# A graph network on one core: the second convolution by tiles in ascending order of edge items, with the rest of the layer inside it

**Trace summary.** How to read it: one execution, slowest core, us unless ns; L and a number is a source line. 1 busy time by engine, 2 the same in 40 slices (tenths; PEclk the granted TensorE clock), 3 DMA queues, 4 the chain that set the end, 5 groups by cost and what they waited for, 6 DMA issues and landing times.

```text
span 5696.9 us, 62300 instructions
## 1 busy us (share of the span) xinstructions
PE 3820.2 (67%) x13751; PEld 2799.5 (49%) x13751; DVE 2191.7 (38%) x6067; ACT 1942.1 (34%) x4712; POOL 2835.5 (50%) x2838
## 2 busy tenths in 40 slices
PE   3555557777798799999355555555655555555669
PEld 2333335556587688888233333333433333333458
DVE  6543345666465411111333333323533333323741
ACT  6332332222355322222333333333433333333532
POOL 2666665555400133333466666666266666666013
PEclk6776668998897899999667666666767666666769
DMA  3333336666696344444533333333233333333212
GB/s 103 104 109 103 108 109 187 201 201 200 192 303 228 95 111 111 111 111 102 147 90 92 91 91 92 91 91 91 80 92 91 91 92 90 91 91 92 74 55 33
DMA packets 322754, 660.31 MB, mean 116 GB/s; under 512 B 60683, under 2 KB 143051, under 8 KB 322278
## 3 DMA queue, kind: packets, MB, share of 16 engines
q0 software_dynamic: 148960, 365.25, 22.6%
q1 hardware_dynamic: 173446, 291.08, 16.9%
HBM read 488.94 MB, written 175.00 MB: 117 GB/s over the span
## 4 chain that ended last, share of the span: by engine, by line
PE 23%; issue 14%; another core or an unknown queue 5%; DVE 5%; ACT 2%; DVEq 1%; SPq 1%; DMA 1%; POOL 0%; POOLq 0%; ACTq 0%
PE bank L1947 18%; DVE reg_b L1465 3%; PE bank L1893 2%; PE bank L1905 1%; PE bank L1865 1%; ACT reg_a L847 1%; DVEq L330 1%; ACT reg_a L857 1%; DVE small L918 1%; DVEq L1465 0%; DMA conv_rows<-work 0%; PE bank L1928 0%; DVEq L1463 0%; SPq L579 0%
## 5 line engine op out<-in xcount | busy, mean ns | idle before, releaser
L1947 PE MATMUL bank<-work,reg_a 128*128 x3520 | 1359.9, 537 | 1133.2 <-issue 872.1
L698 POOL DMA_INDIRECT work<-conv_rows,tables x1662 | 1571.9, 946 | 966.1 <-issue 490.7
L1947 PEld LDWEIGHTS bank<-work,reg_a 128*128 128x128 f32 x3520 | 851.4, 263 | 1641.7 <-issue 1518.9
L1465 DVE TENSOR_TENSOR reg_b<-reg_b,bank 128x257 f32 x1760 | 744.1, 423 | 1663.6 <-PE bank L1947 569.9
L658 POOL DMA_INDIRECT messages<-work,small x880 | 886.1, 1007 | 571.4 <-issue 257.8
L1804 PE MATMUL bank<-reg_b,reg_a 128*128 x1760 | 619.3, 490 | 476.5 <-issue 273.7
L857 ACT ACTIVATE reg_a<-reg_a,ones 128x512 f32<-128x512 f32 x440 | 315.8, 718 | 1503.7 <-PE bank L1947 770.5
L768 ACT ACTIVATE work<-bank,tables 128x256 f32<-128x256 f32 x880 | 397.7, 473 | 1015.5 <-PE bank L1804 552.8
L1804 PEld LDWEIGHTS bank<-reg_b,reg_a 128*128 128x128 f32 x1760 | 370.6, 235 | 694.8 <-issue 655.7
L847 ACT ACTIVATE reg_a<-iota,tables 128x128 f32<-128x128 f32 x1760 | 562.6, 391 | 46.0 <-DVEq L1603 13.1
L669 POOL DMA_INDIRECT work<-expert_in_rows,slot_t x112 | 111.7, 997 | 683.8 <-DVEq L1376 392.4
(11 more groups left out here) (386 smaller groups left out, 3956.7 us busy)
## 6 DMA issues: line engine op xcount, KB each, us to landing
reg_b<-messages SPq DMA_DIRECT2D x290, 258.0 KB
reg_a<-in_L_ffn_W_dram SPq DMA_DIRECT2D x56, 1024.0 KB, 4.9
work<-messages SPq DMA_DIRECT2D x128, 258.0 KB, 3.5
reg_a<-item_rows SPq DMA_DIRECT2D x110, 256.0 KB
work<-conv_rows,tables POOLq DMA_INDIRECT x1662
b_rows<-messages SPq DMA_DIRECT2D x96, 258.0 KB
messages<-work,small POOLq DMA_INDIRECT x880
conv_rows<-work SPq DMA_DIRECT2D x14, 896.0 KB, 4.0
```

The costliest lines, as they stand in the source:

```text
L698: g.indirect_dma_start(GC[:, u, 0:D], None, table, bass.IndirectOffsetOnAxis(ap=BSRC[:, b_:b_ + 1], axis=0)).then_inc(z(f"conv_in{u // 4}" ...
L1465: v.tensor_tensor(acc, acc, ps[i % 8][:, 0:D + 1], ALU.add).then_inc(z("conv_add"), 1)
L1947: pe.matmul(ps[i % 8][:, 0:D + 1], OHP[:, i % OHR, :], GCf[:, bass.ds(offs[i % 4], D + 1)], start=True, stop=True).then_inc(z(f"{tag}_mm"), 1)
```

**Starting point.**

| | us |
|---|---|
| time, median of 3 runs (5694.99 to 5703.15) | 5700.52 |
| time of the profiled execution | 5698.54 |
| its span | 5696.9 |
| busy in the span: TensorE / weight loads | 3820.2 / 2799.5 |
| busy in the span: VectorE / ScalarE / GpSimd | 2191.7 / 1942.1 / 2835.5 |
| granted TensorE clock, mean over the span | 0.773 |

**Task.**

```python
# stage 3, on layernorm(x); x = x + result
h = relu(gcn_conv(h, src, dst, W1, b1))
h = gcn_conv(h, src, dst, W2, b2)        # segment_sum(h[src], dst) @ W2 * deg_in**-0.5 + b2
h = layer_norm(h, gamma, beta)
# stage 4, on x4 = layernorm(x); x = x + result
weights = x4 @ wr + br
k = N // 2
idx = top_k(weights, k)[:k - 1]          # the best 3,124 rows
y = (gelu(x4[idx] @ w1 + b1) @ w2 + b2) * weights[idx]
result = zeros_like(x4).at[idx].set(y) + x4
```

**Modification.** The tiles of the second convolution are ordered by their number of items, ascending (the last tile stays last). The source ranks and target ranks are gathered again by item, the residual tiles are loaded again in the new order during the first convolution, and GpSimd gathers once per item into 20 slots, waiting for TensorE directly. One stream of items runs on TensorE, ScalarE and VectorE; at fixed distances behind the item with which a pair of tiles is surely complete stand that pair's product, two norms, score and feed-forward. The feed-forward now runs on all 49 tiles, straight from SBUF. The search and the choice come at the end and only scale the feed-forward row in a last addition, so that the lists of rows, their gathers and the additions by index are gone.

```diff
+    U2 = 20
-        xn4_t = dram("ffn_in_rows", [T * P, D])
...
+        for_tiles = [(2 * j, min(2, T - 2 * j)) for j in range(PAIRS_)]
+        READY = [NI if 2 * j + 2 > T - 1 else (2 * j + 2) * (NBLK + T - 1) // (T - 1) for j in range(PAIRS_)]
...
+        def due(after, i):
+            return [j for j in range(PAIRS_) if READY[j] + after + 10 * (j == LAST_J) == i]
+        AT_TR, AT_MM, AT_SUM, AT_STD5, AT_SCALE5, AT_NORM5, AT_ADD, AT_STD4, AT_SCALE4, AT_NORM4 = 4, 10, 13, 16, 18, 21, 24, 28, 30, 33
+        AT_FTR, AT_XE, AT_F1, AT_GELU, AT_F2, AT_Y = 38, 41, (44, 48, 52, 56), (46, 50, 54, 58), (61, 62, 63, 64), 67
+        TAIL_J = next(j for j in range(PAIRS_) if READY[j] + AT_FTR > NI + 1)
+        END = READY[LAST_J] + AT_NORM4 + 11
...
@@ SyncE
+            def reloads():
+                for r in range(T):
+                    v = table_offsets(SP_, ROW_P[:, r:r + 1], T - 1)
+                    sp.dma_start(X[:, r, :], x2_t[bass.ds(v[0] * P, P), :]).then_inc(z(f"x_in{r // CH}"), 16)
+                    yield
...
-            relays("p2")
-            sp.wait_ge(z("conv_add"), 2 * NI)
...
+            for r in range(0, T - 1, 2):
+                v = table_offsets(SP_, ROW_P[:, r:r + 1], T - 2)
+                sp.wait_ge(z("sum_set"), r + 1)
+                sp.dma_start(out[bass.ds(v[0] * P, P), :], X[:, r, :]).then_inc(z("sum_out"), 16)
...
@@ GpSimd
+            def gathers_by_rank(table):
+                for i in range(NI):
+                    u = i % U2
+                    if i >= U2 and i % 4 == 0:
+                        pool.wait_ge(z("p2_mm"), i - U2 + 4)
+                    g.indirect_dma_start(GC2[:, u, :], None, table,
+                                         bass.IndirectOffsetOnAxis(ap=source_rank(i), axis=0)
+                                         ).then_inc(z(f"conv_in{u // 4}"), 16)
...
-            gathers("p2", conv2_t)
-
-            pool.wait_ge(z("xn4_out"), 16 * NCH)
-            pool.wait_ge(z("sum_out"), 16 * (NCH + 1))
-            network(**FFN)
+            pool.wait_ge(z("conv_add"), NI)
+            gathers_by_rank(conv2_t)
...
@@ ScalarE
+            for i in range(0, END + 16, 4):
+                if i + 4 < NI:
+                    distances2(i + 4)
+                if i < NI:
+                    act.wait_ge(z("conv_dist"), NI + i + 4)
+                    if i >= OHR:
+                        act.wait_ge(z("p2_mm"), i - OHR + 4)
+                    a.activation(OHP[:, i % OHR:i % OHR + 4, :], DIST[:, i % 8:i % 8 + 4, :], ACT.Relu, scale=-1.0,
+                                 bias=ONES[:, 0:1]).then_inc(z("conv_oh"), 4)
+                for p_ in range(i - 15, i - 11):
+                    for j in due(AT_TR + 2, p_):
+                        transposed2(j)
+                    for j in due(AT_STD5, p_):
+                        std2(j, "a", 0, 3 * NCH)
+                    for j in due(AT_NORM5, p_):
+                        normed5(j)
...
+                    for h, at in enumerate(AT_GELU):
+                        for j in due(at, p_):
+                            if j < TAIL_J:
+                                gelu2(j, 2 * h)
...
@@ VectorE
+            for i in range(END):
+                if i < NI:
+                    if i % 4 == 0:
+                        offs2 = table_offsets(DVE_, ROW_R[:, i:i + 4], (T - 1) * (D + 1))
+                    v.wait_ge(z("p2_mm"), i + 1)
+                    if i:
+                        v.wait_ge(z("conv_add"), NI + i)
+                    acc = ACCf[:, bass.ds(offs2[i % 4], D)]
+                    v.tensor_tensor(acc, acc, ps[i % 4][:, 0:D], ALU.add).then_inc(z("conv_add"), 1)
...
+                for j in due(AT_SUM, i):
+                    product2(j)
+                for j in due(AT_SCALE5, i):
+                    scale2(j, 0, "a", 3 * NCH)
+                for j in due(AT_ADD, i):
+                    residual2(j)
+                for j in due(AT_SCALE4, i):
+                    scale2(j, 1, "b", 0, RS1)
+                    score2(j)
+                for j in due(AT_Y, i):
+                    if j < TAIL_J:
+                        result2(j)
...
-            places(PK, 1)
-            invert("ffn", NFT, T, WV)
-            v.wait_ge(z("sum_out"), 16 * (NCH + 1))
-            network(**FFN)
+            for j in range(TAIL_J, PAIRS_):
+                result2(j)
+            v.wait_ge(z("net_y"), NT + PAIRS_)
+            v.wait_ge(z("norm_norm_b"), PAIRS_)
+            for t in range(T):
+                v.scalar_tensor_tensor(X[:, t, :], ACC[:, t, 0:D], WV[:, t:t + 1], X[:, t, :], ALU.mult, ALU.add
+                                       ).then_inc(z("sum_set"), 1)
...
@@ TensorE
+            def forward_units(j, k0):
...
+                for k in (k0, k0 + 1):
+                    for c in range(KC):
+                        ins = pe.matmul(bank_u(j, k0)[:, k % 2 * PP:k % 2 * PP + n * P], fw1s[:, c, k * P:(k + 1) * P], XE2[:, c, 0:n * P],
+                                        start=(c == 0), stop=(c == KC - 1))
+                    ins.then_inc(z("net_mm1"), 1)
...
+            for i in range(END):
...
+                for j in due(AT_TR, i):
+                    turned(j)
+                for j in due(AT_MM, i):
+                    linear2(j)
...
+                for h, at in enumerate(AT_F1):
+                    for j in due(at, i):
+                        if j < TAIL_J:
+                            forward_units(j, 2 * h)
+                for h, at in enumerate(AT_F2):
+                    for j in due(at, i):
+                        if j < TAIL_J:
+                            forward_rows(j, h // 2, h % 2 * (HC // 2))
+                if i < NI:
+                    if i % 4 == 0:
+                        pe.wait_ge(*gathered2(i // 4))
+                        pe.wait_ge(z("conv_oh"), NI + i + 4)
+                    if i >= 4:
+                        pe.wait_ge(z("conv_add"), NI + i - 3)
+                    pe.matmul(ps[i % 4][:, 0:D], OHP[:, i % OHR, :], GC2[:, i % U2, :], start=True, stop=True
+                              ).then_inc(z("p2_mm"), 1)
```

More of the change, by code:

```diff
@@ L139, in gnn_program @@
         BRB = sb("brb", [P, NE + 1])
[L140 removed]
+        rows = sb("rows", [1, NIP + 2 * NPR + NI + NI // 4 + NB4 + T], I16)
         etab = sb("etab", [1, NT + 4], I32)
@@ L173, in gnn_program @@
                                ((NIP + 2 * NPR, NI), (NIP + 2 * NPR + NI, NI // 4), (NIP + 2 * NPR + NI + NI // 4, NB4)))
+        at = NIP + 2 * NPR + NI + NI // 4 + NB4
+        ROW_R, ROW_P = rows[0:1, NIP:2 * NIP], rows[0:1, at:at + T]
+        assert NIP <= 2 * NPR
         def carve(start, *sizes):
@@ L199, in gnn_program @@
         GC = GCf.rearrange("p (u w) -> p u w", w=D + 1)
+        GC2 = work[:, 0:U2 * D].rearrange("p (u w) -> p u w", w=D)
+        assert U2 * D >= 9 * T * NE + 4 * T and U2 * D + 4 * D <= WORK
+        XT2 = work[:, U2 * D:U2 * D + 2 * D]
+        XE2 = work[:, U2 * D + 2 * D:U2 * D + 4 * D].rearrange("p (c n) -> p c n", c=KC)
+        HT2 = B2B[:, 0:HC * PP].rearrange("p (c n) -> p c n", c=HC)
         BOHP = [BOH8[:, k * 246:(k + 1) * 246].bitcast(BF16)[:, 0:10 * T].rearrange("p (j t) -> p j t", t=T) for k in range(2)]
@@ L437, in gathered, with bank_f, bank_u, in_rank @@
             each = [16 * min(4, NBLK - 4 * k) for k in range(NB4)]
-            return CONV[tag] * sum(each[g % (UC // 4)::UC // 4]) + sum(each[g % (UC // 4):g + 1:UC // 4])
+            return sum(each[g % (UC // 4):g + 1:UC // 4])
+        for_tiles = [(2 * j, min(2, T - 2 * j)) for j in range(PAIRS_)]
+        READY = [NI if 2 * j + 2 > T - 1 else (2 * j + 2) * (NBLK + T - 1) // (T - 1) for j in range(PAIRS_)]
+        assert T % 2 == 1 and NBLK + T - 1 <= NI
+        LAST_J = PAIRS_ - 1
+        DIT = GW1.rearrange("p c d -> p (c d)")[0:T, 0:P]
+        def due(after, i):
[4 more added lines that the diff above has]
+        END = READY[LAST_J] + AT_NORM4 + 11
+        def bank_f(j):
+            return (6, 6) if j < LAST_J else (5, 4)
+        def bank_u(j, k0):
+            return ps[3 if j >= TAIL_J and k0 // 2 % 2 else 7]
+        def in_rank(i):
+            return RC2[:, i // P, 0, i % P:i % P + 1]
+        def source_rank(i):
+            return RC2I[:, i // P, 1, i % P:i % P + 1]
+        def gathered2(g):
+            first = sum(16 * min(4, NBLK - 4 * k) for k in range(NB4) if k % (UC // 4) == g % (U2 // 4))
+            return z(f"conv_in{g % (U2 // 4)}"), first + 64 * (g // (U2 // 4) + 1)
         def expert(engine, j):
@@ L797, in network @@
                 pairs, before = tiles // 2, tiles_before // 2
-                act.wait_ge(z("slots"), 1 + (tag == "ffn"))
+                act.wait_ge(z("slots"), 1)
                 for j in range(pairs):
@@ L890, in _ @@
[L890 to L904, removed]
@@ L905, in _, with transposed2, std2 @@
-            scale_onehots("ffn", NFT, T)
-            network(**FFN)
+            def transposed2(j):
+                r, n = for_tiles[j]
```

(130 more changed lines are left out.)

326 lines of the change are left out of this document (201 added, 125 removed).

**Predicted.** GpSimd's gathers set a floor of 1,098 us, with TensorE and VectorE close to it. Items 1,232 + behind 135 + ahead 15 = 1,382 against 1,605 us, 223 us less: 5,478 us predicted, range 5,340 to 5,630.

**Effect.** Run time went down by 3.0%.

The changed kernel takes 5,525.17 us (median of 8 runs, 5,511.6 to 5,536.61) against 5,696.39 us (8 runs): a ratio of 0.9698, with a 95% interval of 0.9684 to 0.9713, so 171 us or 3.0% less. The profiled executions span 5,696.9 and 5,530.8 us, 166.1 us apart. Four marks in each trace divide that difference.

A forecast was written before the change was run, and what follows sets the result against it.

The forecast's parts named there:

- GpSimd's gathers bound the second convolution, and 880 of them have a floor of 1.25 us each.: Second convolution: 880 gathers at 0.95 us of instruction plus 0.30 us of issue, a floor of 1,098 us.
- the 0.21 us a gather that GpSimd waited for a free slot: Second convolution before the change: 0.21 us of each 1.44 us gather was waiting for a free slot.
- Three in-order engines near one limit; I take 1.40 us an item.: Second convolution: GpSimd, TensorE and VectorE, with four banks and 20 slots between them, miss the floor; 1,232 us.
- Denser work should get a clock above 0.67.: TensorE in the second convolution: denser work should raise its clock above the 0.67 seen before.
- the alternative in which it stays at 0.67: Rival: TensorE three quarters busy, 1,267 us of work, stage some 1,690 us, kernel about 5,940 us; chance of slower 0.14.
- TensorE's work of 1,105 us.: Second convolution: 678 us of items, 76 us of products and 351 us of feed-forward on all rows.
- 678 us for the items: TensorE in the second convolution: 880 items at 0.77 us each.
- 135 us stay behind.: After the items: last three tiles' norms 35 us, search 70 us, final update of 49 tiles with stores 30 us.
- 15 us ahead.: Ahead of the second convolution: building the permuted tables adds perhaps 15 us.

The follow-up runs named there:

- two near copies of the changed kernel: The changed kernel with 24 slots instead of 20, and with ReLU in place of the last feed-forward's GELU: 5,514.36 and 5,496.82 us, stretches 1,321 and 1,311 us.

**Why the forecast of 223 us less came out at 171 us less.**

An item is the product of one block of 128 edges with one tile of 128 rows and its addition to the tile; the stretch of the items runs from the first gather of the second convolution to its last addition.

The cause of the measured gain: 401 us of products, norms, search and feed-forward behind the second convolution became 102 us, and the stretch of the items, into which that work went, grew by 113 us only, although the feed-forward now runs on all 49 tiles instead of the chosen half. With the moved work put behind the items again, the items took 1,266 us instead of 1,332 and the part behind them 668 us instead of 102: 66 us among the items (45 to 55 us against two near copies of the changed kernel on the same chip) buy off 566 us outside. The other 47 of the 113 us stand there without any moved work: 880 gathers in place of 831, still 1.44 us each. The stretch could take the work because TensorE is idle for 571 of its 1,267 us while GpSimd gathers. With all but 20 gathers left out, the same moved work costs 1,007 - 718 = 289 us among the items. The gaps that the gathers leave are what made it cheap.

Step by step:

- **"GpSimd's gathers bound the second convolution, and 880 of them have a floor of 1.25 us each."** Right, and more than the forecast knew. Leaving out 860 gathers brought the items alone from 1,266 to 718 us. But the 0.21 us a gather that GpSimd waited for a free slot before the change stood in the forecast without a cause, and they came back: with no moved work among the items GpSimd still waits 179 us for slots. It is no lack of slots, as in the changed kernel four more changed nothing (1,321 us for the stretch; ratio 0.974 against 0.970 for the change).
- **"Three in-order engines near one limit; I take 1.40 us an item."** This step failed, in size and in reason. The items took 1.49 us each by the starts of their gathers, and the stretch 1,332 us instead of 1,232 us. Even without any moved work among them they take 1.44 us, so the crowding named as the reason has 66 us of the 232 us above the floor of 1,100 us (by single traces the feed-forward 52, the norms 14). The other 166 us come with the gathering: while GpSimd gathers, TensorE's signals that a product is done reach VectorE and GpSimd late, and ahead of 185 additions VectorE stood idle, 576 us in sum, for products that had ended. With plain transfers by SyncE of the same 128 KB no addition waited so and the items took 710 us; with gathers of half the bytes they stayed at 1,261 us. How the gathering holds the signals up stays open.
- **"Denser work should get a clock above 0.67."** Right: the granted clock of that stretch rose to 0.85 (a mean of its two levels, 1.2 and 2.4 GHz), and the alternative in which it stays at 0.67 and the kernel takes 5,940 us did not come. The clock followed how densely TensorE's work lay: 0.69 where the items stood alone between gathers, 0.98 without the gathers. The Trainium skill, "TensorE: Matmul & The Clock Gate", section "What's actually happening", says that the engine is throttled by default and that activity releases it; these runs agree.
- **TensorE's work of 1,105 us.** The engine was busy for 960 us. The largest term, 678 us for the items, was worked out at the old clock of 0.67; the items alone kept TensorE busy for 696 us at 0.69 and for 554 us at 0.98. The forecast expected a higher clock and did not put it into this term.
- **"135 us stay behind."** It was 102 us: 28 us instead of 35 for the last tiles' norms, 46 instead of 70 for search and choice, with the last two pairs' feed-forward in their waits (the old window of 70 us also held the building of the lists of rows), and 28 instead of 30 for the last additions (49 at 0.48 us) and stores.
- **"15 us ahead."** It was 22.5 us.

The sum: after the change the three terms are 1,332.4 + 101.8 + 22.5 = 1,456.7 us, not 1,382: +100 us on the stretch, -33 us behind, +7.5 us ahead. Before it they were 1,219.0 + 400.8 = 1,619.8 us, not 1,605, and the first convolution with its products gave 3.0 us. So 74.7 - 14.8 - 3.0 = 56.9 us, which is what lies between the forecast of 223 us and the 166 us between the profiled spans. That the kernel came within 50 us of the forecast is partly luck: the stretch was 100 us too short in it, the part behind 33 us too long.

ScalarE's 93 loads of its function table, 119 us of its time, which the change brought into the stretch, cost little: with a ReLU in place of the GELU, which needs no such load, the stretch was 21 us shorter on another chip and the ratio to the kernel before was 0.9694 (0.9663 to 0.9726), against 0.9698 with them.

**To carry to other kernels.**

Before work is moved into a stage, ask which engines that stage leaves idle and what keeps them so: here a stage paced by GpSimd's gathers took 420 us of TensorE work for some 66 us. Then test the pace by leaving the suspected cause out, and not only by reading who waits for whom: GpSimd waited for slots, VectorE for TensorE and TensorE for VectorE, and none of these waits named the gathering. When an engine waits for another, compare the end of the awaited instruction with the end of the wait: here they lay up to 11 us apart. Leaving out a kernel's gathers, and putting plain transfers of the same bytes in their place, tells in two runs what they cost beyond their own time.

**What the hardware showed that was not expected.**

GpSimd's indirect gathers hold up TensorE's signals, though the gathered rows have landed long before and the products are done. The 880 items need 718 us without gathers, 710 us with plain transfers of the same bytes from SyncE at 163 GB/s, and 1,266 us with gathers at 92 GB/s or 1,261 us at 46 GB/s. Of the last two, 1,100 us is GpSimd's own pace; the rest comes with stretches in which items are added every 3.5 to 4.2 us instead of every 0.62 us. At the end of such a stretch three signals arrived within 0.1 us, for items whose second matmuls had started 4.5, 8.7 and 12.4 us before.

The Trainium skill, "DMA: Bandwidth & Descriptors", section "SWDGE vs HWDGE vs iDMA", says that a Q7 core of GpSimd computes the descriptors of its transfers and appends them to rings in SBUF, and that transfers issued from SyncE or ScalarE never touch this path. Here plain transfers from SyncE left the items at 710 us; whether the rings are what reaches TensorE's signals no run here shows.
